# A graph layer and a mixture of experts: paired count groups, an even pace of row fetches, and a bias load moved

## The edit

- Build: two count groups run in a row, then the sums of both places (12 or 13 matmuls), then their fetched rows. The tails move back by some places, so the loops get one more round; `z` has two buffers. ScalarE copies both groups of a pair before it converts to bytes. The first fetched rows of an edge tile come 4 places after its start, not 2.
- Product: fetches go at one pace over all 304 places, in two banks of PSUM in turn; the byte loads no longer wait until h is stored.
- The broadcast load of bias 2 moves from the gate to the route, after the second weights; the expert stage waits for it before its first use.

```diff
-    s.low_t, s.z_t, s.zt_t = sb("low", [P, D]), sb("z", [P, D]), sb("zt", [P, 2, P])
+    s.low_t, s.z_t, s.zt_t = sb("low", [P, D]), [sb(f"z{i}", [P, D]) for i in range(2)], sb("zt", [P, 2, P])
...
-    wait(dve, s.tr, s.place[t])
+    wait(dve, s.tr, s.place[t] - 1)
...
+def even_chunks(t, place):
+    at, places = (t - GFIRST) * 8 + place, (NN - GFIRST) * 8
+    return range(at * NG * CHUNKS // places, (at + 1) * NG * CHUNKS // places) if 0 <= at < places else ()
+
+def even_tail(t):
+    ended = [n // CHUNKS for place in range(8) for n in even_chunks(t - 1, place) if n % CHUNKS == CHUNKS - 1]
+    return NN + ended[0] if ended else None
...
 # gather_sum
-        wait(pe, s.z, s.place[NN + k - 1] + 1 if k else 0)
+        wait(pe, s.z, s.place[NN + k - banks] + 1 if k >= banks else 0)
...
 # build_stage, vector
-                    for t in range(NN + 2):
+                    for t in range(NN + 3):
-                            for n in chunks_at(t, q):
+                            for n in chunks_at(t, q, 4):
-                            if q == 1 and k is not None:
+                            if q == 3 and was is not None:
+                                stream_stats(dve, was, m, s)
+                            if q == 5 and k is not None:
                                 stream_add(dve, k, m, s)
-                            if q == 3 and k is not None:
-                                stream_stats(dve, k, m, s)
-                            if q == 5 and a >= 0:
+                            if q == 7 and a >= 1:
+                                stream_stats(dve, a - 1, m, s)
+                            if q == 7 and 0 <= a < NN:
                                 stream_add(dve, a, m, s)
-                            if q == 7 and a >= 0:
-                                stream_stats(dve, a, m, s)
...
 # build_stage, tensor
-                        for q in range(GROUPS):
+                        for pair in range(0, GROUPS, 2):
+                            for q in (pair, pair + 1):
                                 (8 matmuls of group q)
-                                first, end = eighth(q)
+                                first, end = eighth(pair)[0], eighth(pair + 1)[1]
                                 (the sums first to end)
-                            for n in chunks_at(t, q):
-                                gather_sum(pe, n, m, g, s)
-                            if q == 2 and k is not None:
+                            for q in (pair, pair + 1):
+                                for n in chunks_at(t, q, 4):
+                                    gather_sum(pe, n, m, g, s)
+                            if pair == 0 and a >= 1:
+                                stream_transpose(pe, a - 1, m, s)
+                            if pair == 4 and k is not None:
                                 stream_transpose(pe, k, m, s)
-                            if q == 6 and a >= 0:
-                                stream_transpose(pe, a, m, s)
...
 # product_stage
-        edge_ps = ctx.enter_context(nc.psum_tensor("edge_sum_ps_p", [P, 512], F32))
+        edge_ps = [ctx.enter_context(nc.psum_tensor(f"edge_sum_ps_p{i}", [P, 512], F32)) for i in range(2)]
-                sp.wait_ge(m.h_kept, 16 * NB)
                 with when(sp, m, GOOD):
                     (all loads and stores)
+                sp.wait_ge(m.h_kept, 16 * NB)
...
 # gate_stage, sync (the same load of eb2 into m.b2 is added to route_stage behind its four loads of ew2)
-                        sp.dma_start(m.b2[:].rearrange("p e n -> p (e n)"),
-                                     eb2.rearrange("e n -> (e n)").rearrange("(a n) -> a n", a=1).to_broadcast([P, NE * D])).then_inc(s_bias, 16)
...
 # expert_stage
-                            pe.wait_ge(m.s_weights2, 64)
+                            pe.wait_ge(m.s_weights2, 80)
```

More of the change, by code:

```diff
@@ L706, in bank_of @@
 def bank_of(t, s):
-    return s.edge_ps if t >= NN else s.banks[t % len(s.banks)]
+    return s.edge_ps[(t - NN) % len(s.edge_ps)] if t >= NN else s.banks[t % len(s.banks)]
 def stream_low(act, t, m, s):
@@ L729, in stream_transpose @@
     for c in range(2):
-        last = pe.transpose(s.zt_ps[:, c * P:(c + 1) * P], s.z_t[:, c * P:(c + 1) * P], m.ident[:])
+        last = pe.transpose(s.zt_ps[:, c * P:(c + 1) * P], s.z_t[s.place[t] % 2][:, c * P:(c + 1) * P], m.ident[:])
     last.then_inc(s.tr, 1)
@@ L755, in edge_tail, with tail_order @@
     return NN + GAT.index(t) - 1 if t in GAT[1:] else None
-def tail_order(lag):
-    return [tile for t in range(NN + lag) for tile in (edge_tail(t), t - lag) if tile is not None and tile >= 0]
+def even_chunks(t, place):
[4 more added lines that the diff above has]
+    return NN + ended[0] if ended else None
+def tail_order(lag, tail):
+    return [tile for t in range(NN + lag) for tile in (tail(t), t - lag) if tile is not None and tile >= 0]
 def gather_buffers(ctx, nc, m, tag):
@@ L789, in gather_sum, with chunks_at @@
     k, c = divmod(n, CHUNKS)
+    banks = len(s.edge_ps)
     if c == 0:
         pe.wait_ge(g.ident_set, 1)
-        wait(pe, s.z, s.place[NN + k - 1] + 1 if k else 0)
-        pe.matmul(s.edge_ps[:], g.ident[:], m.h[:, NN + k, :, :].rearrange("p a d -> p (a d)"), start=True, stop=False)
+        wait(pe, s.z, s.place[NN + k - banks] + 1 if k >= banks else 0)
+        pe.matmul(s.edge_ps[k % banks][:], g.ident[:], m.h[:, NN + k, :, :].rearrange("p a d -> p (a d)"), start=True, stop=False)
     pe.wait_ge(g.hot, n + 1)
     pe.wait_ge(g.rows_in[n % GROWS], 16 * (n // GROWS + 1))
-    pe.matmul(s.edge_ps[:], g.one[n % GONES][:], g.rows[n % GROWS][:].bitcast(F32R), start=False, stop=(c == CHUNKS - 1)).then_inc(s.chunk, 1)
-def chunks_at(t, place):
+    pe.matmul(s.edge_ps[k % banks][:], g.one[n % GONES][:], g.rows[n % GROWS][:].bitcast(F32R), start=False, stop=(c == CHUNKS - 1)).then_inc(s.chunk, 1)
+def chunks_at(t, place, free=GFREE):
     for k in range(NG):
         if GAT[k] <= t < GAT[k + 1]:
-            i, places = (t - GAT[k]) * 8 + place - GFREE, (GAT[k + 1] - GAT[k]) * 8 - GFREE
+            i, places = (t - GAT[k]) * 8 + place - free, (GAT[k + 1] - GAT[k]) * 8 - free
             if i >= 0:
@@ L860, in _ @@
                     dve.tensor_copy(g.ident[:], m.ident[:]).then_inc(g.ident_set, 1)
-                    for t in range(NN + 2):
-                        a, k = t - 2, edge_tail(t)
+                    for t in range(NN + 3):
+                        a, k, was = t - 2, edge_tail(t), edge_tail(t - 1)
                         for q in range(GROUPS):
@@ L890, in _ @@
                 with when(pe, m, GOOD):
-                    for t in range(NN + 2):
-                        a, k = t - 2, edge_tail(t)
-                        for q in range(GROUPS):
[L894 to L902, removed]
-                                first, end = eighth(q)
-                                b = t - 1
-                                if q == 0:
+                    for t in range(NN + 3):
+                        a, b, k = t - 2, t - 1, edge_tail(t)
+                        for pair in range(0, GROUPS, 2):
+                            for q in (pair, pair + 1):
+                                if t < NN:
+                                    pe.wait_ge(s_one, t * (2 * GROUPS) + 2 * (q + 1))
+                                    wait(pe, s_ev, t * GROUPS + (q - RING + 1))
+                                    for v in range(2):
+                                        for c in range(4):
+                                            last = pe.matmul(group_ps[q % RING][:, 4 * v + c, 0:KEYS], lo1[q % AHEAD][:, v, :, c],
+                                                             key1[q % AHEAD][:, 2 * v + c // 2, :, c % 2], start=True, stop=True)
+                                    last.then_inc(s_group, 1)
+                            if 0 <= b < NN:
+                                first, end = eighth(pair)[0], eighth(pair + 1)[1]
+                                if pair == 0:
                                     pe.wait_ge(s_ev, t * GROUPS)
@@ L935, in _ @@
                                     wait(act, s_byte_v, (t - 1) * len(BY_VECTOR))
[L936 to L947, removed]
@@ L948, in _ @@
-                            if q == 2 and k is not None:
-                                stream_relu(act, k, m, s)
-                            if q == 6 and a >= 0:
-                                stream_relu(act, a, m, s)
+                                for q in (pair, pair + 1):
+                                    act.wait_ge(s_group, t * GROUPS + (q + 1))
+                                    act.activation(counts[r][:, :, q * 16:(q + 1) * 16].rearrange("p h (v d) -> p h v d", d=BD),
+                                                   group_ps[q % RING][:, :, 0:KEYS].rearrange("p v (h d) -> p h v d", d=BD),
+                                                   ACT.Copy).then_inc(s_ev, 1)
@@ new lines, in _ @@
+                            if pair == 0 and k is not None:
```

(37 more changed lines are left out.)

12 lines of the change are left out of this document (7 added, 5 removed).

## What the kernel has to compute

```python
def _gcn_conv(z, W, b, row, col, n):        # twice, each followed by relu and batch norm
    norm = _gcn_norm(row, col, n)           # dis[row] * dis[col], dis = deg ** -0.5
    h = z @ W
    msg = h[row] * norm[:, None]
    return jax.ops.segment_sum(msg, col, num_segments=n) + b
...
def _L0_ffn_ref(x, gate_w, gate_b, w1, b1, w2, b2, gamma, beta):   # 16 experts, 2 per token
    topk_vals, topk_idx = jax.lax.top_k(x @ gate_w + gate_b, 2)
    topk_w = jax.nn.softmax(topk_vals, axis=-1)
    h = relu(x @ w1 + b1); expert_out = h @ w2 + b2
    return layernorm(x + sum(topk_w * selected expert_out)) * gamma + beta
```

## The kernel as it stood

| what | value |
|---|---|
| time, median of 3 (lowest to highest) | 2190.72 us (2187.81 to 2195.74) |
| profiled execution: time, span | 2190.08 us, 2188.3 us |
| busy in the span: TensorE, VectorE, ScalarE, GpSimd | 1883.8, 1179.3, 963.3, 1288.8 us |
| 600 to 800 us (build): TensorE, VectorE, ScalarE busy | 199.47, 145.99, 128.06 us |
| 600 to 800 us: VectorE's wait for the ReLU of tails | 40.6 us |
| 1060 to 1100 us (product): TensorE busy, matmuls | 40.00 us, 182 |
| copy of a count group by ScalarE, mean | 826 ns |
| transfer of bias 2 (2048 KB) in the gate, issue to landing | 9.5 us |

### Profiler output for the unedited kernel

One profiled execution on the slowest core, in us unless ns is written; L12 is line 12 of the kernel. 1 busy time (PEld: TensorE's weight loads), 2 busy tenths in 40 slices (PEclk: granted clock), 3 DMA queues, 4 the chain that ended last, 5 costly groups with the idle time before them and its releaser, 6 DMA issues. The chain is left out here.

```text
span 2188.3 us, 37236 instructions
## 1 busy us (share of the span) xinstructions
PE 1883.8 (86%) x11530; PEld 1555.7 (71%) x11530; DVE 1179.3 (54%) x3302; ACT 963.3 (44%) x1748; POOL 1288.8 (59%) x1119
## 2 busy tenths in 40 slices
PE   1588999999999999779999999995627999999940
PEld 1466777777777777568887788884527999999940
DVE  6766767777777775533334333333665333333348
ACT  0365666666666665632222222223613444444434
POOL 5464556667565654037777777773432666666634
PEclk9988999999999999899999999997958999999975
DMA  4477666667666665767777777775977888888868
GB/s 99 131 276 251 186 190 189 191 195 212 189 193 187 184 189 172 271 245 246 246 246 249 246 255 250 246 224 164 267 227 165 217 208 214 216 208 214 214 168 256
DMA packets 270249, 464.62 MB, mean 212 GB/s; under 512 B 37870, under 2 KB 170508, under 8 KB 269924
## 3 DMA queue, kind: packets, MB, share of 16 engines
q0 software_dynamic: 82976, 229.58, 41.4%
q1 hardware_dynamic: 186908, 231.78, 31.6%
q10 hardware_dynamic: 168, 0.83, 0.2%
HBM read 356.61 MB, written 111.88 MB: 214 GB/s over the span
## 5 line engine op out<-in xcount | busy, mean ns | idle before, releaser
L778 POOL DMA_INDIRECT edge_rows_b<-h_rows,edge_src x360 | 431.6, 1199 | 263.3 <-PE edge_sum_ps_b L796 216.2
L778 POOL DMA_INDIRECT edge_rows_p<-h_rows,edge_src x360 | 396.8, 1102 | 237.6 <-DMA h_rows<-h 90.1
L909 PE MATMUL sum_ps_b<-h,counts 128*128 128x512 f32 x1911 | 521.7, 409 | 0.0
L1425 PE MATMUL sum_ps_p<-h,wide 128*128 128x512 f32 x1911 | 487.8, 393 | 11.1 <-DVE wide L1339 11.1
L1425 PEld LDWEIGHTS sum_ps_p<-h,wide 128*128 128x128 f32 x1911 | 356.2, 188 | 84.1 <-DVE wide L1339 11.5
L909 PEld LDWEIGHTS sum_ps_b<-h,counts 128*128 128x128 f32 x1911 | 338.1, 190 | 57.6
L938 ACT ACTIVATE counts<-group_ps 128x784 fp32r<-128x784 f32 x312 | 257.7, 826 | 205.0 <-PE group_ps L899 204.0
L1953 POOL DMA_INDIRECT moe_sums<-ye,slot_target x114 | 181.5, 1592 | 93.7 <-DVE ye L2026 92.8
L1990 PE MATMUL ye_ps<-ew,hidT 128*128 x912 | 215.6, 379 | 0.0
L852 DVE TENSOR_TENSOR lo_onehot<-iota,loT 128x1024 bf16<-128x1024 f16 x312 | 212.9, 682 | 0.0
L899 PEld LDWEIGHTS group_ps<-key_onehot,lo_onehot 128*128 128x128 bf16 x2496 | 142.4, 116 | 87.0 <-issue 34.6
(11 more groups left out here) (289 smaller groups left out, 2671.7 us busy)
## 6 DMA issues: line engine op xcount, KB each, us to landing
expert_w<-in_L_ffn_w SPq DMA_DIRECT2D x114, 512.0 KB, 4.3
bytes_in<-counts SPq DMA_DIRECT2D x39, 784.0 KB, 7.2
counts<-count_bytes SPq DMA_DIRECT2D x273, 96.0 KB
h_rows<-h SPq DMA_DIRECT2D x48, 512.0 KB, 4.2
y_parts<-moe_sums SPq DMA_DIRECT2D x48, 256.0 KB, 3.4
ew<-in_L_ffn_w SPq DMA_DIRECT2D x4, 2048.0 KB, 19.7
moe_sums<-z_b POOLq DMA_DIRECT2D x1, 6784.0 KB, 24.2
z_t<-zt_b SPq DMA_DIRECT2D x49, 128.0 KB
```

The source lines that it names most:

```text
L778: pool.indirect_dma_start(out=g.rows[n % GROWS][:], out_offset=None, in_=m.hrows, in_offset=bass.IndirectOffsetOnAxis(ap=m.edge_src[:, k, ...
L909: last = pe.matmul(sum_ps[b % 2][:], counts[b % 2][:, h, :], m.h[:, h, :, :].rearrange("p a d -> p (a d)"), start=(h == 0), stop=(h == NT ...
L1425: last = pe.matmul(sum_ps[t % 2][:], counts[t % 2][:, h, :], m.h[:, h, :, :].rearrange("p a d -> p (a d)"), start=(h == 0), stop=(h == NT ...
```

## On the chip

Change in run time: -1.1%.

The changed kernel takes 2168.00 us (median of three, 2165.73 to 2168.99) where the kernel before took 2190.72 us: a ratio of 0.9894, with a 95% interval of 0.9875 to 0.9913. The profiled execution took 2165.73 us with a span of 2164.0 us, against 2190.08 and 2188.3 us, so the two traces differ by 24.3 us. The same work is in both (11530 matmuls). Cut at the first or last instruction of each stage, read from the two traces, the spans divide as follows.

The account below looks back on a forecast made before the run. The prediction took TensorE to bound the kernel where the change acts, and summed 18 - 2 + 5 + 3 + 4 - 1 = 27 us saved, giving 2163 us, range 2138 to 2184.

Parts of the forecast that it names:

- Pairing in the count stage: Build: 156 fewer changes of kind on TensorE at about 0.1 us save 14 to 23 us, taken as 18.
- The way to a slower time that was named: Build: later byte conversions delay VectorE's one-hots; reaching TensorE in 39 tiles loses 32 us and pairing's 18; about 2213; slower 0.07.
- The last tile's later tail: End of build: the last tile's tail comes one round later, about 2 us lost.
- Even pace in the product: Product: even fetches and a second bank end about 5 of 5.9 us TensorE idle time before fetched-row matmuls.
- Earlier byte loads: Start of the product: byte loads issued at 944.25 though the last h store was issued by 941.30; 3 us saved.
- Bias 2 out of the gate: Gate: the last z tile, awaited 4.86 us, lands behind 2 MB of bias 2; without it 4 us are saved.
- Bias 2 in the route: Route: the 2 MB come ahead of the weight-column store, but its arithmetic ends later still; 1 us charged.

## Review

### Why the prediction was right, and where its terms were off

The forecast was 2163 us, 27 us faster; the kernel took 2168.0 us, 22.7 us faster by the medians and 24.3 by the profiled spans. Three stages carry it: the count stage 9.9 us, the product 9.7, the gate 4.7. The causes, by the two traces and by runs that undid one part each, are TensorE's shorter stream in the count stage (about 18 us before the losses) together with one early wait for fetched rows that fell away there, the even pace of fetches in the product, and the bias load taken out of the gate. Direction and stages were right. That the total came so near is in part luck: in the count stage a loss of about 10 us and a gain of 5.9 us, neither of them in the sum, stood against each other, and the product gave 4.7 us more than forecast.

- **Pairing in the count stage: forecast 18 us, 16 after the later tail; the stage measured 9.9.** The mechanism was right, and so was the size of the shorter stream. From one tile's first count group to the next one's, the median over 35 tiles fell from 17.88 to 17.42 us, 0.46 us a tile or about 18 us over all 39. With TensorE's order alone put back as it was, this median was 17.75 us, so the order is worth about 13 us (a pair of places takes 4.12 us where two single ones took 4.20), and by subtraction the moved tails and the rest about 5. The forecast had 14 us from its rows (156 times 0.09) and a little for the tails; its upper end of 23 us followed from none of its rows. The whole count stage of that run, 714.6 us against 701.4 with pairs and 711.3 before the change, includes waits of its own. Wrong was that the sum held no loss: over the 35 tiles, the time above 35 such medians rose from 0.6 to 10.7 us, as TensorE waited for one-hots (9.4 us in the stage, where it had waited 1.6) and for fetched rows. And the sum left out a gain. Before, TensorE stood 6.54 us in the second tile for the first fetched rows, and its granted clock was 0.50 right after; with these rows used two places later, this tile fell from 27.8 to 21.9 us. More than half of the stage's 9.9 us came from this one place. No run put that part back alone.
- **The way to a slower time that was named (ScalarE converts to bytes later, so VectorE waits for byte stores): the wait came, its price mostly did not.** VectorE waited 163.9 us for these stores after 10.7 before, yet TensorE lost 9.4 us to late one-hots, not 32. With eight byte buffers both waits vanished, and the count stage fell only to 698.4 and 699.5 us in two forms (700.5 to 707.1 in three profiles with four buffers), while TensorE's weight loads waited 16.5 us for fetched rows (six or seven buffers for these in place of eight), against 7.1 to 13.1. The forecast did not see what else delays the one-hots: since the tails moved, a ReLU waits until the one buffer that it writes has been stored. With these stores issued at once, ScalarE's wait for them fell from 42.2 to 1.5 us, TensorE's for one-hots from 9.4 to 4.9, and the count stage took 698.6 us.
- **The last tile's later tail: forecast 2 us lost; measured 1.0 between the last sum and the statistics of the norm.**
- **Even pace in the product: forecast 5 us; measured 9.7.** This term was put at half of what came. It was taken from the 5.9 us of idle time ahead of the fetched-row matmuls, but these matmuls' weight loads had waited 12.0 us in the same stretches, and the second figure is the near one. The Trainium skill's page "Perfetto Trace Analysis" says under "Identifying the Most-Contended Engine" that the busy share of matmuls is not a good measure of how close TensorE is to its roofline, and names the busy share of its weight loads among what to use instead. The traces agree: in the two stretches where three tiles share 36 fetches, the weight loads were busy 9.4 us less than at the 82% of an undisturbed stretch, near the 9.7 us that the change won, and the matmuls only 5.9 us less than fully. That the pace did it and not the second bank is shown by the run with the old pace and two banks: 540.6 us for the product, against 540.7 before and 531.0 after.
- **Earlier byte loads: forecast 3 us; measured 1.3.** The loads no longer wait until the last store of h has landed, but the first is still issued 1.80 us after the last of these stores was issued (2.95 before), at the start of a new stage. What fills that time the traces do not name.
- **Bias 2 out of the gate: forecast 4 us; measured 4.7, and about 7 by the later profiles.** The last z tile landed 8.8 us after its issue, 1.0 us behind the 2 MB; after, the slowest z tile took 5.1. With the load put back alone, the wait of ScalarE for that tile came back (6.49 us), the gate took 93.9 us against a mean of 87.1 in six profiles without it, and the kernel 2172.5 us. The Trainium skill's page "DMA: Bandwidth & Descriptors" says under "Queues, rings and completion order" that an engine consumes the descriptors of a ring in order; that the small transfer issued behind the large one on one queue landed late agrees with it.
- **Bias 2 in the route: forecast 1 us lost; measured 0.7, no more than the stage varies (77.9 to 78.7 us in six profiles with the load there).** There the load took 17.6 us to land, and the store of the weight columns was issued 44.0 us after the route's first transfer and not 37.8. The route's arithmetic ends later than either.

### What to carry to other kernels

Size what a pipelined TensorE loses by the waits of its weight loads, located in time, before trusting the idle time of its matmuls: where they cluster names the cause (here two stretches in which three tiles carried what four carried elsewhere). Fetches from memory that were spread over the whole stage at one pace, and not within each tile's share of it, ended these waits here; the count stage kept the uneven pace, and once its one-hots were in time, late rows were what TensorE waited for. Before a change is credited with what a stage gained, divide the stage by tiles: here over half of one stage's net gain lay in a single tile that the forecast had not looked at. When the order of one engine is changed, follow each buffer it frees: a long wait of another engine may be mere earliness, and only what reaches the busiest engine counts.

### What the runs showed of the hardware that was not expected

The same code of a stage does not always take the same time. The product with the even pace took 531.0, 531.1, 532.2, 531.3, 531.4 and 531.2 us in six profiles, but the unchanged code of build 701.4, 707.1 and 700.5 us in three, and the gate without the bias load 85.6 to 89.9 us in six. The count stage and the gate, where TensorE or ScalarE at times wait for transfers, vary by several us from run to run; a difference of 3 us in such a stage, read from one profile each, settles little.

A wait of TensorE can cost more than its length. Before the change it stood 6.54 us in the second tile of the count stage, and its granted clock was 0.50 (1.2 GHz) from 180 to 185 us. From the end of this wait, one fetched-row matmul, a count group and six sums took 3.92 us, and the same again right after 2.10 us (granted clock 0.98 from 186 to 189 us).
